# The query product and the first router layer moved into the pair loop of cross attention, in a fused decoder layer

## What was changed

The query product moves into `cross(p)`, for pair p-2, and uses composite weights made at the start: `units[:, k]` holds W_qv's part k (plus the identity for k = 0) times a centring matrix (128 columns), and beside it the same times the centred Wr1 (64 columns). One accumulation of four 192-column products thus gives the centred sum and the raw router units of a pair, by rows. The softmax over tokens, the head vectors and the norms move into `cross` as well, the norms' inverse roots as chains of VectorE operations. For 16 pairs they are finished in groups of 4, 4, 4, 2 and 2. The router's scale and bias enter with the gelu, after the transposition.

Token rows in device memory lose their padding (14 columns of 128 in place of 16). The gates are doubled, and the gathered row itself is added to each expert's result, so the last stage only sums two loads (with four times the epsilon). The ring of gathered tiles grows from 4 to 8.

```diff
+    RING = 8
+    OUT_RING = 4
+    TOKENS = B * T
+    PARTS = [(0, 4), (4, 9), (9, FULL)]
+    GROUPS = [(0, 4), (4, 8), (8, 12), (12, FULL)]
...
+            def with_heads(d):
+                pool.wait_ge(h_heads_kept, d + 1)
+                if d >= 2:
+                    pool.wait_ge(c_query, 2 * d - 2)
+                u = 2 * d % 4
+                pool.tensor_tensor(x4[:, u:u + 2].rearrange("p t (b i) -> p (t b) i", b=2),
+                                   xnT[:, 2 * d:2 * d + 2].rearrange("p t (b i) -> p (t b) i", b=2),
+                                   hcb[:, 4 * d:4 * d + 4].unsqueeze(2).broadcast_to([P, 4, HALF]),
+                                   ALU.mult).then_inc(h_x4, 1)
...
+            def batch_exp(d):
+                act.wait_ge(h_shifted, d + 1)
+                if d >= 1:
+                    act.wait_ge(h_weights_turned, d)
+                act.activation(ba[:, :, 0:T], rT[:, :, 0:T], ACT.Exp).then_inc(h_exp, 1)
+
+            def x2_rows(n):
+                act.wait_ge(c_inverse, n + 1)
+                for t in range(*FINISHED[n]):
+                    last = act.activation(x2[:, t], x2[:, t], ACT.Copy, scale=rstd[:, t:t + 1])
+                last.then_inc(d_rows_normed, 1)
...
             def cross(p):
                 if p >= 1:
                     kept_hq(p - 1)
@@ -766,8 +814,13 @@
                     hq_turned(p - 1)
                 if p + 2 < PAIRS:
                     turned_ctx(p + 2, p % 2, 2)
+                if p % 2 == 1:
+                    batch_exp(p // 2)
+                if p + 2 < PAIRS:
                     turned_x(p + 2)
                     turned_ctx(p + 2, p % 2, 4)
+                if p in (6, 10, 14):
+                    x2_rows(p // 4 - 1)
                 if p + 1 < PAIRS:
                     for g in range(NG):
                         exponentials(p + 1, g)
@@ -777,6 +830,7 @@
             turned_ctx(0, 0, 0)
...
+                    pe.wait_ge(m_kept, 4 + g)
                 if g == 2:
                     pe.wait_ge(b_exp_evenD, 2 * p + 1)
                 elif not before(p, 1):
@@ -1057,13 +1060,54 @@
                     if p == 0:
                         pe.wait_ge(a_squared, PAIRS)
                         pe.wait_ge(a_v_kept, 2 * PAIRS)
+                        pe.wait_ge(m_kept, 3)
                 if not before(p, 1):
                     pe.wait_ge(b_exp, NG * (p - 1) + g + 1)
+                    if g == 0:
+                        pe.wait_ge(h_weight_cols, p // 2)
+                    if g == 1:
+                        pe.wait_ge(h_heads_kept, p // 2)
+                    if g == 2 and p >= 3:
+                        pe.wait_ge(c_kept, p - 2)
                 for b in range(2):
                     last = pe.matmul(psS[b * HALF:(b + 1) * HALF, g], xw[:, u, b * HALF:(b + 1) * HALF],
                                      cxT[:, u, b, g * W:(g + 1) * W], start=True, stop=True)
                 last.then_inc(b_sim, 1)
 
+            def turn_row_max(d):
+                pe.wait_ge(b_row_max, 2 * d + 2)
+                pe.wait_ge(b_exp, NG * (2 * d + 1) + 1)
+                pe.transpose(psR, rm_all[:, 2 * d:2 * d + 2], ident[:, :]).then_inc(h_turned, 1)
+
+            def turn_weights(d):
+                pe.wait_ge(h_weights, d + 1)
+                pe.transpose(psB, ba[:, :, :].rearrange("p u i -> p (u i)"), ident[0:2, 0:2]).then_inc(h_weights_turned, 1)
+
+            def heads(d):
+                pe.wait_ge(h_weight_cols, d + 1)
+                pe.wait_ge(b_rows_kept, 2 * d + 2)
+                pe.wait_ge(b_exp, NG * (2 * d + 1) + 2)
+                for j in range(2):
+                    last = pe.matmul(psH[:, 2 * j:2 * j + 2], rows[:, 2 * d + j], wcol[:, 2 * d + j], start=True, stop=True)
+                last.then_inc(h_heads, 1)
+
+            def query(c, psP, parts, first, last):
+                features = (xnT[:, c], hqT[:, c], x3[:, c], x4[:, c % 4])
+                for k in parts:
+                    if k == 1:
+                        pe.wait_ge(b_hqT, c + 1)
+                    if k == 2:
+                        pe.wait_ge(h_x3, c + 1)
+                    if k == 3:
+                        pe.wait_ge(h_x4, c // 2 + 1)
+                    done = pe.matmul(psP, features[k], units[:, k], start=(k == first), stop=(k == last))
+                if k == last:
+                    done.then_inc(c_query, 1)
+
+            def query_rows(c):
+                pe.wait_ge(b_exp, NG * (c + 3))
+                query(c, psP, (0, 1, 2, 3), 0, 3)
...
             def cross(p):
 
                 def next_ctx(*groups):
@@ -1073,6 +1117,8 @@
 
                 next_ctx(0, 1)
                 turn_exp(p, 0)
+                if p % 2 == 1:
+                    turn_row_max(p // 2)
                 turn_exp(p, 1)
                 if p >= 1:
                     turn_hq(p - 1)
@@ -1081,11 +1127,37 @@
                 if p + 2 < PAIRS:
                     turn_x(p + 2)
                 next_ctx(4, 5)
-                if p + 1 < PAIRS:
-                    for g in range(NG):
-                        similarities(p + 1, g)
+                if p % 2 == 1:
+                    turn_weights(p // 2)
+                if p >= 2:
+                    query_rows(p - 2)
+                if p % 2 == 1:
+                    heads(p // 2)
+                for g in range(NG):
+                    similarities(p + 1, g)
                 for g in range(NG):
                     values(p, g)
+
...
+            def unit_products(bank, *parts):
+                for i, k in enumerate(parts):
+                    dst = PS[:, bank, i * (P + R1):(i + 1) * (P + R1)]
+                    last = pe.matmul(dst, wqvT[:, k], centre[:, :], start=True, stop=(k > 0))
+                    if k == 0:
+                        last = pe.matmul(dst, ident[:, :], centre[:, :], start=False, stop=True)
+                last.then_inc(m_made, 1)
 
...
+            p = PAIRS - 1
+            turn_exp(p, 0)
+            turn_row_max(p // 2)
+            turn_exp(p, 1)
+            turn_hq(p - 1)
+            query_rows(p - 2)
+            turn_hidden(2, 0, 0, 4)
+            turn_exp(p, 2)
+            turn_weights(p // 2)
+            values(p, 0)
+            values(p, 1)
+            heads(p // 2)
+            values(p, 2)
+            turn_hidden(3, 1, 4, 6)
+            pe.wait_ge(h_heads_kept, p // 2 + 1)
+            query(p - 1, PS[:, 3, 0:P + R1], (0, 1, 2), 0, 3)
+            turn_hq(p)
+            query(p - 1, PS[:, 3, 0:P + R1], (3,), 0, 3)
+            query(p, PS[:, 2, 0:P + R1], (0, 3, 1, 2), 0, 2)
+            logits(1, 7, 0, 4).then_inc(r_logits, 1)
+            pe.wait_ge(c_kept, p - 1)
+            logits(2, 4, 4, 6)
+            turn_hidden(4, 5, 6, 7)
+            turn_hidden(5, 6, 7, 8)
+            logits(3, 4, 6, 7)
+            logits(4, 4, 7, 8).then_inc(r_logits, 1)
 
             pe.wait_ge(r_chosen, 1)
             pe.matmul(PS[:, 0, 0:E], below[:, :], in_row[:, :], start=True, stop=True)
@@ -1230,7 +1251,7 @@
 
             def turn_rows(k, r):
...
+            def shifted(d):
+
+                dve.wait_ge(h_turned, d + 1)
+                rows = rT[:, :, 0:T]
+                link(dve.tensor_scalar(rows, psR.rearrange("p (u i) -> p u i", u=2)[:, :, 0:T], bsim[:, :], None, ALU.add))
+                link(dve.tensor_reduce(bmx[:, :, :], rows, AX.X, ALU.max))
+                dve.tensor_tensor(rows, rows, bmx[:, :, :].broadcast_to([2, 2, T]), ALU.subtract).then_inc(h_shifted, 1)
+
+            def batch_weights(d):
+                dve.wait_ge(h_exp, d + 1)
+                link(dve.tensor_reduce(bmx[:, :, :], ba[:, :, 0:T], AX.X, ALU.add))
+                link(dve.reciprocal(bmx[:, :, :], bmx[:, :, :]))
+                dve.tensor_tensor(ba[:, :, 0:T], ba[:, :, 0:T], bmx[:, :, :].broadcast_to([2, 2, T]),
+                                  ALU.mult).then_inc(h_weights, 1)
+
+            def weight_cols(d):
+                dve.wait_ge(h_weights_turned, d + 1)
+                dve.tensor_tensor(wcol[:, 2 * d:2 * d + 2, :], psB.unsqueeze(2).broadcast_to([P, 2, 2]),
+                                  halves[:, :].unsqueeze(1).broadcast_to([P, 2, 2]), ALU.mult).then_inc(h_weight_cols, 1)
+
+            def keep_heads(d):
+                dve.wait_ge(h_heads, d + 1)
+                dve.tensor_copy(hcb[:, 4 * d:4 * d + 4], psH).then_inc(h_heads_kept, 1)
+
+            def keep_query(c, psP):
+                dve.wait_ge(c_query, c + 1)
+                if c == 0:
+                    dve.wait_ge(m_kept, 3)
+                dve.tensor_tensor(zu[:, c], psP, unit_bias[:, :], ALU.add).then_inc(c_kept, 1)
+                dve.wait_ge(c_kept, c + 1)
+                dve.bn_stats(st[:, c], x2[:, c]).then_inc(c_stats, 1)
+
+            def inverse_roots(out, part, eps, done, n):
+
+                link(dve.tensor_scalar(spread[:, part], mv[:, part, 1], eps, None, ALU.add))
```

(181 more changed lines are left out.)

466 lines of the change are left out of this document (150 added, 316 removed).

## What the kernel has to compute

```python
x = _layernorm(x + attn(x))                                   # kernelized self attention, 16 heads
# cross attention: hc is x, hq is the context
Sim = (hc @ w1)[:, :, None] + (hq @ w2)[:, None, :] + einsum('bid,bjd->bij', hc * w3, hq) + b_sim[0]
A = softmax(Sim, axis=2);  hq_hat = A @ hq
Batt = softmax(max(Sim, axis=2), axis=1)
hc_bar = einsum('bi,bid->bd', Batt, hc)[:, None, :]
feats = concatenate([hc, hq_hat, hc * hq_hat, hc * hc_bar], axis=-1)
x = _layernorm(x + feats @ W_qv + b_qv)                        # W_qv is 512 x 128
# router of a feed forward layer with 8 experts, 2 for each token
h = x @ Wr1 + br1                                              # 64 units
h = (h - mean(h)) * rsqrt(var(h) + 1e-6) * ln_scale + ln_bias
logits = gelu(h) @ Wr2 + br2
output = sum over the top 2 experts of weight * (x1 * gelu(x2)) @ W2[e]   # 128 -> 2*512 -> 128
x = _layernorm(x + output)
```

## Baseline

| what | value |
|---|---|
| median of 3 runs | 446.76 us (446.66 to 447.35) |
| the profiled execution's own time | 446.7 us |
| its span | 445.0 us |
| PE (TensorE matmul) busy | 381.7 us, 86% |
| DVE (VectorE) busy | 314.7 us, 71% |
| ACT (ScalarE) busy | 225.8 us, 51% |
| POOL (GpSimd) busy | 137.8 us, 31% |
| mean granted TensorE clock | 0.93 of full speed |
| chain that ended last | PE 72%, DVE 16%, issue 4%, POOL 3%, ACT 3%, DMA 2% |

### One profiled run, no edit

How to read it: one execution, slowest core, us unless ns; L and a number is a source line. 1 busy time by engine, 2 the same in 40 slices (tenths; PEclk the granted TensorE clock), 3 DMA queues, 4 the chain that set the end, 5 groups by cost and what they waited for, 6 DMA issues and landing times.

```text
span 445.0 us, 10341 instructions
## 1 busy us (share of the span) xinstructions
PE 381.7 (86%) x3237; PEld 301.5 (68%) x3238; DVE 314.7 (71%) x990; ACT 225.8 (51%) x585; POOL 137.8 (31%) x189
## 2 busy tenths in 40 slices
PE   8999999989999999999999898351499999999900
PEld 4566666557788877888876565240499999999800
DVE  3899999967856677666675347679367777777736
ACT  3555555525455554455553415443266666666504
POOL 4233211200010000110001030306737677777341
PEclk9999999999999999999999999555599999999965
DMA  5999920000555666556630330701111111112053
GB/s 126 212 247 226 375 85 1 0 2 1 140 141 160 182 159 187 148 141 152 186 80 1 91 100 0 186 5 12 29 29 42 46 46 46 49 39 52 16 187 85
DMA packets 33972, 44.64 MB, mean 100 GB/s; under 512 B 12650, under 2 KB 26733, under 8 KB 33932
## 3 DMA queue, kind: packets, MB, share of 16 engines
q1 hardware_dynamic: 31548, 39.78, 34.7%
q0 software_dynamic: 2240, 4.28, 4.0%
q10 hardware_dynamic: 144, 0.07, 0.1%
HBM read 38.74 MB, written 5.70 MB: 100 GB/s over the span
## 4 chain that ended last, share of the span: by engine, by line
PE 72%; DVE 16%; issue 4%; POOL 3%; ACT 3%; DMA 2%; DVEq 0%; ACTq 0%; SPq 0%; POOLq 0%
PE PS L1246 14%; PE PS L1063 10%; PE PS L1013 9%; PE PS L1041 9%; PE PS L1256 7%; PE PS L1025 5%; PE PS L988 3%; PE PS L1132 2%; PE PS L944 2%; DVE mx L1333 2%; POOL turned L619 2%; PE PS L979 1%; DVE phi L1344 1%; PE PS L955 1%; PE PS L937 1%
## 5 line engine op out<-in xcount | busy, mean ns | idle before, releaser
L1246 PE MATMUL PS<-xgT,arena 128*128 128x128 f32 x560 | 70.5, 281 | 0.0
L1246 PEld LDWEIGHTS PS<-xgT,arena 128*128 128x128 f32 x560 | 67.7, 198 | 0.0
L742 ACT ACTIVATE mid<-PS,nm 128x500 f32<-128x500 f32 x48 | 31.9, 673 | 51.8 <-DVE nm L1418 51.8
L1405 DVE COPY turned<-PS 128x500 f32<-128x500 f32 x48 | 32.5, 677 | 35.3 <-PE PS L1013 34.6
L1013 PE MATMUL PS<-ident,arena 125*128 125x125 f32 x384 | 51.5, 275 | 1.4 <-DVE turned L1405 0.7
L1041 PEld LDWEIGHTS PS<-arena,mid 125*64 125x64 f32 x768 | 43.0, 137 | 8.4 <-issue 8.3
L1013 PEld LDWEIGHTS PS<-ident,arena 125*128 125x128 f32 x384 | 41.3, 141 | 6.9 <-issue 3.2
L883 ACT ACTIVATE turned<-PS,b1c 128x128 f32<-128x128 f32 x140 | 39.9, 367 | 11.7 <-PE PS L1246 10.5
L573 POOL TENSOR_TENSOR rm_all<-rs,nm 128x1 f32<-128x1 f32 x16 | 3.7, 231 | 135.6 <-DVE nm L1418 135.6
L1041 PE MATMUL PS<-arena,mid 125*64 125x128 f32 x768 | 44.7, 273 | 0.0
L1707 DVE SCALAR_TENSOR_TENSOR turned<-PS,b1c,turned 128x128 f32<-128x128 f32 x140 | 39.4, 344 | 7.4 <-PE PS L1246 3.9
(11 more groups left out here) (227 smaller groups left out, 675.4 us busy)
## 6 DMA issues: line engine op xcount, KB each, us to landing
arena<-in_ctx SPq DMA_DIRECT2D x32, 672.0 KB
w1s<-in_L_ffn_W SPq DMA_DIRECT2D x8, 512.0 KB, 7.4
arena<-in_ctx SPq DMA_DIRECT2D x32, 78.0 KB
arena<-in_L_ffn_W SPq DMA_DIRECT2D x8, 256.0 KB, 4.8
x_rows<-xnT SPq DMA_DIRECT2D x2, 1024.0 KB, 7.0
wide<-expert_rows SPq DMA_DIRECT2D x8, 256.0 KB, 4.8
wide<-in_x SPq DMA_DIRECT2D x2, 448.0 KB
out<-wide SPq DMA_DIRECT2D x8, 112.0 KB
```

The costliest lines, as they stand in the source:

```text
L1246: last = pe.matmul(PS[:, 1 + 2 * u + half, c * P:(c + 1) * P], w1t[:, u, half * F + c * P:half * F + (c + 1) * P], xgT[:, u], start=True, ...
L1405: dve.tensor_copy(cxT[:, u, g // 3, g % 3 * W:(g % 3 + 1) * W], psC[:, 1]).then_inc(b_ctx_odd, 1)
```

## On the chip

The edit cost 2.2% of the run time.

The changed kernel took 456.71 us (median of 4 runs, 455.16 to 458.85) against 446.71 us before (also four runs): the ratio is 1.0225, with a 95% interval of 1.0182 to 1.0267. It is slower by 10.0 us. The span of the profiled execution went from 445.0 to 455.7 us.

What follows compares the result with a forecast made beforehand. Cross attention was taken as bound by TensorE, so added work is paid in full. 26 - 25 - 3.5 gave about -2.5 us before 5 us of new waits; predicted 448.5 us, range 440.5 to 455.5.

Steps and rivals of the forecast that it cites:

- The work put into the loop: Cross attention on TensorE: query products 19 us, turns and head products about 5, composite weights 2; together 26 us more.
- The stretch behind the loop: Last values' end to second logits: 45 us become about 20, set by VectorE's five inverse-root chains; gives back 25 us.
- The waits: Cross attention: TensorE's weight turn waits about 0.7 us in eight pairs, root chains crowd three more; both put at 5 us.
- The last stage: Final sums: without GpSimd's 1.25 us sums that VectorE waits for, and with 14 columns, it ends 3.5 us earlier.
- The forecast's own way to 443 us: Strongest faster case: copies fit TensorE's longer pairs, no new wait, tail ends a few us sooner; faster had chance 0.42.

## Afterwards

### Why the prediction was wrong

The forecast was 448.5 us with a range of 440.5 to 455.5; measured were 456.71 us. It put "slower" first, with a chance of 0.50, but by 1.8 us, and it was 10.0. Its own terms (26 us of work, 25 and 3.5 us given back, 5 us of waits) add up to +2.5 us, that is 449.2 and not 448.5.

The main cause: the changed kernel makes TensorE, which sets the pace of cross attention, stand still for short VectorE operations at fixed places of its list, most of all in pair 1, then in pair 3 and in every pair from 5 on. With those VectorE operations cut short, and TensorE's work untouched, the pair loop was 13.7 us shorter and the time fell from 456.71 to 444.42 us, 1.8 us under the 446.24 us that the kernel before took beside it. So the change without most of these waits is a small gain, and the waits turned it into a loss.

Step by step:

- **The work put into the loop.** The forecast was 24 us for fourteen times four products, the turns and the heads, and 2 us for the composite weights at the start. Measured were 25.6 us (the loop with VectorE's operations cut short against the loop before; some 0.8 us of it are waits left in pair 1) and 2.0 us. Right. An even pair without a wait grew from 9.57 to 10.88 us, 1.31 us for four 192-column products, where the sum had 1.35 (its own rows, 1.88 us for two 512-column products, give 1.41 by columns). The Trainium skill, in "TensorE: Matmul & The Clock Gate", section "Wait — 56ns, not 53.3ns?", states that back-to-back matmuls start one after the other by their columns at 2.4 GHz, with some 2.5 ns on top. The trace agrees that the price goes by the columns (0.33 us for 192, 0.94 us for 512), but not on its size: for 192 columns that rule gives 0.08 us (estimate from the page), and these products of 32-bit floats took four times that.
- **The stretch behind the loop.** The forecast was that 45 us become about 20, with VectorE's five chains of twelve operations as the limit. Measured were 18.99 us, so 26.0 came back and not 25. Right, with the reason: VectorE works there without a hole, in steps of 0.20 us. The Trainium skill, in "VectorE: DVE Perf Modes", section "The TRN2 errata — SBUF-src ops pay a fixed extra latency per instruction", says that a VectorE operation that reads from SBUF pays a fixed cost per instruction, which many small ones pay each. The trace agrees: 0.16 us for 4 columns, 0.42 us for 256.
- **The waits.** This is the step that failed. The forecast named both kinds in their right places: TensorE's turn of the batch weights waiting for VectorE in odd pairs (about 0.7 us; measured 0.61 us of idle time and 0.7 to 0.8 us of period) and the chains of roots that crowd the next pair. But it set both together at 5 us, though its own first term, 0.7 us in eight pairs, is 5.6 already. The loop paid 13.7 us: 4.8 in odd pairs 3 to 13; 5.0 in pairs 6, 8, 10, 12 and 14, five pairs and not three, since the norms of the units are such chains too, at 0.9 to 1.1 us each; 2.4 in pair 1 and 1.5 in pair 15. This one term is 8.7 us short and is the miss. The other terms are off by +1.6 us (work), -1.0 (the stretch behind the loop), +1.8 (last stage) and -2.7 (experts), and nearly cancel.
- **Pair 1.** It was not looked at by itself. VectorE there still has the old chain of roots of the kernel before, with the wait that came of it (0.71 us before, 0.60 after), and the new operations of the token softmax come behind it with two more waits (0.61 and 0.70 us). In the profiled execution the clock then went to 0.51 for 3.5 us, which cost 1.64 us (14.84 against 13.20 us for the same pair in two executions with the same three waits where it stayed at 1.00). So 1.6 of the 13.7 us are the clock, and not in each run.
- **The last stage.** The forecast was 3.5 us less, measured 1.7. The waits for GpSimd's sums went, but the first loads came 0.50 us later behind the last scatter, and the second part of them then held VectorE up by 1.10 us. The wait for the slower helper had hidden one for the DMA: GpSimd itself had waited 0.70 and 0.60 us for later loads in the kernel before.
- **The experts.** No change was forecast; the stretch is 2.71 us shorter. Over the start of it the granted clock came back sooner: 0.95 in the stretch from 6.9 to 9.9 us behind the first gather, against 0.62 from 7.1 to 10.1 us before. Why it did, and what the longer ring has to do with it, was not tried.

Two other readings fell. If TensorE's new work had been the cost, nothing would have come back from shorter VectorE chains. If VectorE's total work had been the limit, taking three of the four products away would have moved little; it made the even pairs shorter by their full 0.97 us. The order alone is worth something too: with the products put ahead of the turn of the weights, odd pairs went from 12.38 to 12.03 us, and a smaller wait, of 0.25 us, came up at the next step. The forecast's own way to 443 us, with VectorE's copies fitting into the longer pairs and no new wait, did not come: TensorE stood idle 0.61 us in each odd pair from 3 to 13. Whether a kernel with all of the work can be ordered so that no wait is left was not tried.

### What to carry to other kernels

Moving work from a stage that waits into a loop whose engine is full is paid at its full length (here 25.6 us), and against it stands what the old stage gets shorter (here 26.0 us); sum up both, and then walk through the helper engine's list once for every place where the full engine now waits for it. A helper that is busy three quarters of the time (here 15.32 of 20.00 us) can still be late at each of them: what counts is the number and the place of its small dependent operations between a result and the engine that needs it, here six behind the row maxima and twelve in front of a copy. And when such waits are found, multiply them by the pairs that have them before writing down their sum.

### What the runs showed of the hardware

TensorE's granted clock went to 0.51 within a stage in which no single idle time on it was longer than 0.70 us: it had been busy for 8.14 of the 10.20 us before, and had waited three times in the last five. In two other executions with the same three waits it stayed at 1.00 (pair 1 took 13.20 us and not 14.84). So behind a row of short waits the clock can fall and cost more than the waits, and not in each run; that the waits made it fall is not shown, since no run took them away alone. The four runs of the changed kernel lie 3.7 us apart, with mean clocks of 0.930 to 0.938, the slowest at the lowest clock.
